# A windowed-attention FFN block: another order around the centring product, the mask by 64x64 tiles, the turned half in one operation, the norm limit on ScalarE

## The chip, the cores and the metric

The kernel runs on one core of a Trainium2 chip. The metric is the device time of one execution in microseconds; before the change three runs gave 1247.13, 1253.63 and 1258.52 us, median 1253.63 us.

## The reference, cut to what matters

A stream `x` of 2 x 1024 tokens by 128 channels goes through a linear-attention block, an FFN block, an RWKV block and the FFN block again. The change lies in the FFN block, which is called twice and holds two layers each time:

```python
def _layer(x, wqkv, qs, ksc, wo, lg, lb, w1, b1, w2, b2):
    q, k, v = split(shift_token(x) @ wqkv)          # 8 heads of 64
    q = l2norm(q) * qs; k = l2norm(k) * ksc          # t / clip(norm(t), 1e-12)
    q, k = rotary_xpos(q, k)   # q*cos*scale + rotate_half(q)*sin*scale
    o = local_attention(q, k, v)  # windows of 64: own and previous window
    # mask = (i < j) | (i > j + WINDOW) | (j == -1), softmax
    x = x + o @ wo
    h = shift_token(x)
    h = (h - mean(h)) / sqrt(var(h) + 1e-05) * lg + lb
    a, g = split(h @ w1 + b1)
    return x + (a * gelu(g)) @ w2 + b2
```

All tensors are float32; only the mask and the identity that carries it are bf16.

## The kernel before, in words

The function `ffn` cuts a layer into 8 tiles of 128 tokens, each for both batch entries (`b` 0 and 1), so that two layers are 16 tiles. It is a software pipeline written out by hand: one stage `g` works on four tiles at once, on1 on tile g (projection, norms, rotation), on2 on tile g-1 (rest of the queries and keys, scores, softmax, batch 0's values), on3 on tile g-2 (batch 1's values, output projection, residual, centring, variance) and on4 on tile g-3 (hidden layer, GELU, down projection, `give_out`). Stages 0 to 3 and 16 to 18 are written out, stages 4 to 15 are a hardware loop of six turns with two stages each. So there are 12 loop stages in a call and 24 in the kernel. In the loop, addresses that depend on the tile are computed in registers in front of the instruction that uses them.

Every engine executes its own list of calls `run(...)` in order; semaphores hold an instruction until its inputs are there. The lists are at lines 1148 to 1162 (TensorE), 1252 to 1266 (ScalarE), 1382 to 1397 (VectorE) and 1436 to 1442 (GpSimd). The pieces that the prediction follows:

- TensorE: `project` (L1023), `hidden` (L1133), `similar` (mask product L1035, then scores L1044 to L1048), `turn_p` (L1071, transposes of the probabilities), `down` (L1144), `attend` (L1091), `turn_qk` (L1059), `out_proj` (L1103), `take_mean_off` (L1113, the centring product), `variance` (L1118).
- `add_attention` on VectorE (L1348) adds the output projection to the residual stream, and two copies L948 and L949 write the shifted tile `h2` (`h` in the profile's rows), which the centring product reads. They go from SBUF to SBUF on 64 partitions each.
- `rotate` (L1309 to L1311): one product with the cosine table, two with the halves of the sine table. `norms` sums squares (L1318) and limits them from below (L1321) on VectorE; ScalarE takes logarithm and exponential (L1191, L1194). GpSimd adds the halves (`sum_halves`, L1419), multiplies with the norms (`scale_qk`, L1425), multiplies the probabilities with the inverse sums (`scale_probs`, L1432) and copies the next input tile (`take_in`, L948 and L949 on GpSimd). `take_in` waits for `y_done` of tile g-3's predecessor, and `project` of batch 0 waits for `take_in`.
- The mask is one table of 128 x 128 values for each tile; `similar` brings it into two PSUM banks with two 128 x 128 products of 512 columns, whose address is computed from the tile.

## Time and profile before

| | us |
|---|---|
| three runs, median | 1253.63 |
| profiled execution, device time | 1243.95 |
| its span, first to last instruction | 1242.1 |
| first projection of the first FFN call, start | 360.99 |
| last `give_out` of that call, end | 746.88 |

Over the whole span TensorE is busy 1083.4 us (87%), VectorE 877.1 us, ScalarE 797.3 us, GpSimd 564.7 us. The first FFN call fills the span from 361.0 to 746.9 us, and the second one has the same form. A timeline row gives the start, the length and the instruction, and at its end the engine's idle time before it and what ended it. A row that merges several records (x6) runs from the start of the first to the end of the last; matmuls follow each other before the one ahead has ended, so the time that a block takes is the distance to the start of the next block. A float32 matmul has two records.

### The profile page before, as it was taken

How to read it: one execution, taken by the hardware profiler on the slowest of the kernel's cores; microseconds unless marked ns; L12 is line 12 of the kernel's file. 1: busy time of each engine (PE TensorE's matmuls, PEld its weight loads, DVE VectorE, ACT ScalarE, POOL GpSimd, SP SyncE). 2: the span in 40 equal slices, each digit the busy share in tenths (PEclk: the TensorE clock that was granted, in tenths of full speed). 3: DMA queues.
4: the chain of work that ended last, by engine and by line, in shares of the span. 5: the costliest groups of instructions: out<-in, count | busy, mean ns of one | idle time of the engine just before them, and what ended most of it. 6: DMA issues, size and time to landing. Idle time of an engine off the chain costs nothing. (4 is left out here: it accounts for less than half of the span.)

```text
span 1242.1 us, 36075 instructions
## 1 busy us (share of the span) xinstructions
PE 1083.4 (87%) x12344; PEld 741.5 (60%) x12344; DVE 877.1 (71%) x1662; ACT 797.3 (64%) x2210; POOL 564.7 (45%) x425
## 2 busy tenths in 40 slices
PE   6869999989977999999999876456899999999986
PEld 3357775667724767667776652122677676776764
DVE  2747774777837888788788636665888788887843
ACT  5535554545535787787877755833687887878772
POOL 0134440534526656556565410333756565565630
PEclk9979999999989999999999998777999999999997
DMA  2794333133001100102010000000101001110001
GB/s 71 170 262 76 54 54 52 22 45 42 3 26 36 35 19 22 30 17 59 17 25 25 17 1 18 0 25 17 35 19 36 17 17 42 34 34 17 22 12 34
DMA packets 31252, 48.44 MB, mean 39 GB/s; under 512 B 4196, under 2 KB 19384, under 8 KB 30904
## 3 DMA queue, kind: packets, MB, share of 16 engines
q1 hardware_dynamic: 31160, 47.18, 17.2%
q8 instruction: 62, 1.02, 0.4%
q14 instruction: 30, 0.25, 0.1%
HBM read 23.05 MB, written 7.34 MB: 24 GB/s over the span
## 5 line engine op out<-in xcount | busy, mean ns | idle before, releaser
L1023 PE MATMUL bank<-wqkv,h 128*128 (+1 forms) x384 | 190.7, 635 | 19.1 <-DVE rot_b L1311 12.2
L1425 POOL TENSOR_TENSOR rot_a<-rot_b,qk_scale 128x1024 f32<-128x1024 f32 x64 | 121.7, 1902 | 155.6 <-ACT qk_scale L1194 155.3
L1204 ACT ACTIVATE prob<-bank,neg_max 128x128 f32<-128x128 f32 x512 | 179.6, 380 | 12.1 <-DVE neg_max L1327 11.8
L1419 POOL TENSOR_TENSOR rot_b<-rot_a,rot_b 128x1024 f32<-128x1024 f32 x64 | 151.0, 2359 | 46.9 <-DVE rot_b L1311 46.7
L1432 POOL TENSOR_TENSOR prob<-prob,p_inv 128x1024 f32<-128x1024 f32 x64 | 121.4, 1896 | 103.2 <-DVE p_inv L1333 103.2
L1023 PEld LDWEIGHTS bank<-wqkv,h 128*128 128x128 f32 x384 | 73.5, 200 | 95.8 <-issue 77.6
L427 POOL TENSOR_TENSOR feat_k<-x_ext 128x504 f32<-128x504 f32 x56 | 66.6, 1188 | 131.3 <-PE bank L652 131.2
L1204 ACT ACTIVATION_READ_ACCUMULATOR prob<-bank,neg_max 128x1 f32 x512 | 112.6, 220 | 0.0
L1133 PE MATMUL bank<-hn,w 128*128 128x256 f32 (+1 forms) x384 | 95.9, 403 | 11.3 <-DVE hn L1361 6.6
L788 DVE SCALAR_TENSOR_TENSOR sq_diag<-sq,square 128x512 f32<-128x512 f32 x64 | 64.7, 1011 | 49.3 <-ACT sq L756 48.5
L740 ACT ACTIVATE f_main<-bank,square 128x512 f32<-128x512 f32 x56 | 38.5, 687 | 91.6 <-PE bank L664 91.6
L1186 ACT ACTIVATE qk_sq<-bank 128x512 f32<-128x512 f32 x128 | 72.3, 630 | 36.8 <-PE bank L1023 29.6
L1133 PEld LDWEIGHTS bank<-hn,w 128*128 128x128 f32 (+1 forms) x384 | 71.7, 189 | 40.4 <-issue 18.2
L1309 DVE TENSOR_TENSOR rot_a<-bank,rot 128x512 f32<-128x512 f32 x128 | 88.1, 688 | 7.6 <-issue 5.2
L1212 ACT ACTIVATE c_sq<-bank 128x256 f32<-128x256 f32 x32 | 12.3, 383 | 117.8 <-PE bank L1113 117.8
L920 ACT ACT_TABLE_LOAD x64 | 82.1, 1283 | 1.1
L1327 DVE TENSOR_REDUCE neg_max<-bank 128x4 f32<-128x512 f32 x128 | 81.8, 680 | 1.3 <-PE bank L1048 1.3
L1295 DVE COPY v_nat<-bank 128x512 f32<-128x512 f32 x64 | 43.8, 685 | 51.2 <-PE bank L1023 51.2
L1318 DVE TENSOR_REDUCE ss<-qk_sq 128x16 f32<-128x1024 f32 x64 | 77.5, 1210 | 0.0
L1046 PE MATMUL bank<-kT,qT 64*64 64x128 f32 x1024 | 75.7, 280 | 0.0
L1044 PEld LDWEIGHTS bank<-kT,qT 64*64 64x64 f32 x1024 | 59.0, 133 | 27.4 <-issue 27.4
L1059 PE MATMUL bank<-square,rot_a 128*128 128x128 f32 x512 | 70.6, 281 | 4.1 <-POOL rot_a L1425 3.5
(162 smaller groups left out, 2835.6 us busy)
## 6 DMA issues: line engine op xcount, KB each, us to landing
v_mix<-v_nat SPq DMA_DIRECT2D x64, 256.0 KB, 3.5
parts_dram<-part SPq DMA_DIRECT2D x16, 384.0 KB, 6.5
q_stack<-parts_dram SPq DMA_DIRECT2D x48, 128.0 KB, 4.6
k_stack<-parts_dram SPq DMA_DIRECT2D x48, 128.0 KB, 7.5
rot<-in_rot SPq DMA_DIRECT2D x2, 1024.0 KB, 13.3
wqkv<-in_wqkv SPq DMA_DIRECT2D x1, 1536.0 KB, 17.0
w<-in_w SPq DMA_DIRECT2D x4, 341.0 KB, 3.2
x_tok<-in_x SPq DMA_DIRECT2D x4, 256.0 KB, 3.9
```

The costliest lines, as they stand in the source:

```text
L920: f(*args)
L1023: last = pe.matmul(bank[:, :], h[:, par, b, :], wqkv_flat[:, bass.ds(layer1 + k * INNER, INNER)], start=True, stop=True)
L1046: pe.matmul(bank[WIN:P, o:o + P], q[rows, WIN:P], k_[rows, 0:P], start=False, stop=True, skip_group_check=True)
L1133: last = pe.matmul(hid_bank[c][0:m, k * BP:(k + 1) * BP], w1[:, k * HID + c0:k * HID + c0 + m], hn[:, :], start=True, stop=True, skip_grou ...
L1186: act.activation(qk_sq[:, k * INNER:(k + 1) * INNER], qk_bank[k][:, :], ACT.Square)\
L1204: last = act.activation(prob[:, b, hd, :], sim_bank[half][:, hh * P:(hh + 1) * P], ACT.Exp, bias=neg_max[:, b, half, hh:hh + 1], accum_out ...
L1309: dve.tensor_tensor(ra, x, tab(k, 0, DH), ALU.mult)
L1318: dve.tensor_reduce(ss[:, b, 0, :], qk_sq[:, :].rearrange("p (h d) -> p h d", d=DH), AX.X, ALU.add).then_inc(S["ss_in"], 1)
L1327: dve.tensor_reduce(neg_max[:, b, half, :], sim_bank[half][:, :].rearrange("p (h n) -> p h n", n=P), AX.X, ALU.max, negate=True).then_inc( ...
L1419: pool.tensor_tensor(rot_b[:, b, :], rot_a[:, b, :], rot_b[:, b, :], ALU.add)\
L1425: pool.tensor_tensor(rot_a[:, b, :].rearrange("p (h d) -> p h d", d=DH), rot_b[:, b, :].rearrange("p (h d) -> p h d", d=DH), qk_scale[:, b ...
L1432: pool.tensor_tensor(prob[:, b], prob[:, b], p_inv[:, b, :].unsqueeze(2).to_broadcast([P, HEADS, P]), ALU.mult)\
```

## The change

1. The lists are put in another order on all four engines. On TensorE `down` goes from behind `turn_p(1)` to behind the centring product; batch 0's `turn_p` goes ahead of the centring product; batch 1's projection is split, with its first two thirds ahead of `turn_p(1)`. On VectorE `add_attention` goes ahead of both rotations of batch 1, `give_out` goes from the middle of the stage to its end, behind both. On ScalarE `square_qk(1)` goes behind `copy_qk(1)`, `copy_qk(0)` ahead of `softmax(1)`.
2. The mask product is done as four 64 x 64 tiles of 512 columns instead of two of 128 x 128. Three of the four quarters are the same for all tiles; the fourth is copied by GpSimd (`edge`) into a small buffer `upper` in each stage. The waits of `similar` are taken before the last matmul of the block ahead.
3. The turned half of the rotation is one product over 512 columns with the two halves of each head exchanged, instead of two of 256.
4. The lower limit of the squared norms is a Relu on ScalarE, with the limit added back in the logarithm, instead of an operation of VectorE.
5. Waits: `attend(0)` now waits for `y_done` of tile g-3, before `attend(1)` did.

```diff
@@ -62,10 +63,8 @@
     none = np.full((WIN, WIN), NEG)
-    mask = np.zeros((P, NT, P), np.float32)
-    for t in range(NT):
-        mask[:WIN, t] = np.concatenate([own, prev if t else none], axis=1)
-        mask[WIN:, t] = np.concatenate([prev, own], axis=1)
+    mask = np.concatenate([none, *([prev] * (NT - 1)), own, prev, own], axis=1)
+    mask = np.concatenate([mask, mask], axis=0)
@@ -861,6 +862,8 @@
         y1 = s("y1", [P, B, 1 + N])
+        upper = s("upper", [P, 2, P], BF16)
+        lower = mask[:, (NT + 1) * WIN:(NT + 3) * WIN]
@@ -1025,17 +1028,21 @@
-        def similar(b):
-            t = g2 % NT
+        def wait_similar(b):
+            w(pe, "edge_in", g2 + 1)
...
             w(pe, "k_out", 2 * g2 + b + 1)
-            off = t * P
             w(pe, "exp_done", 4 * g2 + 2 * b)
+        def similar(b):
+            if not (on4 if b == 0 else on3):
+                wait_similar(b)
             for half in range(2):
-                pe.matmul(sim_bank[half][:, :].rearrange("p (h n) -> p h n", h=4), identB[:, :],
-                          mask.rearrange("p t n -> p (t n)")[:, bass.ds(off, P)].unsqueeze(1)
-                          .to_broadcast([P, 4, P]),
-                          start=True, stop=False, skip_group_check=True)
+                rows = slice(half * WIN, half * WIN + WIN)
+                for to, limits in ((slice(0, WIN), upper[rows, par2, :]), (slice(WIN, P), lower[rows, :])):
+                    pe.matmul(sim_bank[half][to, :].rearrange("p (h n) -> p h n", h=4),
+                              identB[rows, rows], limits.unsqueeze(1).to_broadcast([WIN, 4, P]),
+                              start=True, stop=False, skip_group_check=True)
@@ -1076,12 +1083,12 @@
             mixed(pe, m, slot)
-            if b == 0:
+            if b == 1:
+                w(pe, "o_out_0", m + 1)
+            elif on4:
+                at_least(pe, y_done, G0 + g4 + 1)
+            else:
                 w(pe, "mid_done", m)
-            else:
-                w(pe, "o_out_0", m + 1)
-                if on4:
-                    at_least(pe, y_done, G0 + g4 + 1)
@@ -1100,6 +1107,8 @@
             for c in range(INNER // P):
+                if c == INNER // P - 1 and on2:
+                    wait_similar(1)
@@ -1130,6 +1139,8 @@
             for k in range(2):
+                if k == 1 and c == HORDER[-1] and on2:
+                    wait_similar(0)
@@ -1138,8 +1149,7 @@
             pe.wait_ge(S["ld_w2"], (g4 // NT + (2 * call + 1)) * 32)
-            w(pe, "mid_done", g4 + 1)
-            w(pe, "o_out_0", cap(g4 + 2, NG))
+            w(pe, "mid_done", cap(g4 + 2, NG))
@@ -1148,15 +1158,15 @@
         run(on1, (project, 0))
         run(on4, *((hidden, c) for c in HORDER))
         run(on2, (similar, 0))
+        run(on1, (project, 1, (0, 1)))
         run(on3, (turn_p, 1, g - 2))
-        run(on4, (down,))
-        run(on1, (project, 1))
+        run(on1, (project, 1, (2,)))
         run(on3, (attend, 1, g - 2, par))
         run(on2, (turn_qk, 1, g - 1))
         run(on3, (out_proj,))
-        run(on2, (similar, 1))
+        run(on2, (similar, 1), (turn_p, 0, g - 1))
         run(on3, (take_mean_off,))
-        run(on2, (turn_p, 0, g - 1))
+        run(on4, (down,))
         run(on3, (variance,))
         run(on1, (turn_qk, 0, g))
         run(on2, (attend, 0, g - 1, 1 - par))
@@ -1187,8 +1197,12 @@
         def norms(b, g):
+            w(act, "ss_in", 2 * g + b + 1)
+            act.activation(ss[:, b, 1, :], ss[:, b, 0, :], ACT.Relu, bias=eps_col[:, 3:4])\
+                .then_inc(S["ss_clipped"], 1)
             w(act, "ss_clipped", 2 * g + b + 1)
-            act.activation(ss[:, b, 2, :], ss[:, b, 1, :], ACT.Ln, scale=SS_SHIFT).then_inc(S["ss_log"], 1)
+            act.activation(ss[:, b, 2, :], ss[:, b, 1, :], ACT.Ln, scale=SS_SHIFT,
+                           bias=eps_col[:, 4:5]).then_inc(S["ss_log"], 1)
@@ -1250,20 +1264,18 @@
                 .then_inc(S["o_out_0"], 1)
...
         run(on1, (square_qk, 0))
-        run(on4, (act.preload_act_table_set, GELU_SET), (gelu, 0), (gelu, 1), (gelu, 2))
-        run(on3, (copy_o,))
-        run(on4, (act.preload_act_table_set, EXP_SET))
+        run(on4, (act.preload_act_table_set, GELU_SET), (gelu, 0), (gelu, 1), (gelu, 2),
+            (act.preload_act_table_set, EXP_SET))
         run(on2, (norms, 1, g - 1))
-        run(on3, (copy_p, 1, g - 2))
+        run(on3, (copy_o,), (copy_p, 1, g - 2))
         run(on2, (softmax, 0, (0, 1)))
-        run(on1, (square_qk, 1))
         run(on2, (copy_qk, 1, g - 1, 1 - par))
-        run(on1, (norms, 0, g))
+        run(on1, (square_qk, 1), (norms, 0, g))
         run(on3, (square_centred,))
         run(on2, (copy_p, 0, g - 1))
         run(on3, (inverse_std,))
+        run(on1, (copy_qk, 0, g, par))
         run(on2, (softmax, 1, (0, 1)))
-        run(on1, (copy_qk, 0, g, par))
...
     normalise(act)
     slots(act, stage)
@@ -1299,16 +1311,16 @@
             x = qk_bank[k][:, :].rearrange("p (h d) -> p h d", d=DH)
+            x_turned = qk_bank[k][:, :].rearrange("p (h t d) -> p h t d", t=2, d=DH // 2)[:, :, ::-1, :]
...
             rb = rot_b[:, b, k * INNER:(k + 1) * INNER].rearrange("p (h d) -> p h d", d=DH)
-            HF = DH // 2
-            def tab(i, lo, hi):
-                return rot_flat[:, bass.ds(tab1 + (i * NT * DH + lo), hi - lo)]\
-                    .unsqueeze(1).to_broadcast([P, HEADS, hi - lo])
-            dve.tensor_tensor(ra, x, tab(k, 0, DH), ALU.mult)
-            dve.tensor_tensor(rb[:, :, 0:HF], x[:, :, HF:DH], tab(2 + k, 0, HF), ALU.mult)
-            last = dve.tensor_tensor(rb[:, :, HF:DH], x[:, :, 0:HF], tab(2 + k, HF, DH), ALU.mult)
+            def tab(i):
+                return rot_flat[:, bass.ds(tab1 + i * NT * DH, DH)].unsqueeze(1)\
+                    .to_broadcast([P, HEADS, DH])
+            dve.tensor_tensor(ra, x, tab(k), ALU.mult)
+            last = dve.tensor_tensor(rb.rearrange("p h (t d) -> p h t d", t=2), x_turned,
+                                     tab(2 + k).rearrange("p h (t d) -> p h t d", t=2), ALU.mult)
@@ -1317,9 +1329,6 @@
                               AX.X, ALU.add).then_inc(S["ss_in"], 1)
-            w(dve, "ss_in", 2 * g + b + 1)
-            dve.tensor_scalar(ss[:, b, 1, :], ss[:, b, 0, :], 1e-24, None, ALU.max)\
-                .then_inc(S["ss_clipped"], 1)
@@ -1381,22 +1390,24 @@
         run(on4, (normalise_mid,))
         run(on2, (norms, 1, g - 1))
+        run(on1, (copy_values, 0))
         run(on3, (invert_sums, 1, g - 2))
-        run(on1, (copy_values, 0), (rotate, 0, 0))
+        run(on1, (rotate, 0, 0), (rotate, 0, 1))
         run(on4, (gate, 0), (gate, 1), (gate, 2))
-        run(on1, (rotate, 0, 1))
         run(on2, (maxima, 0))
-        run(on4, (give_out,))
         run(on3, (copy_p, 1, g - 2))
         run(on1, (norms, 0, g))
+        run(on3, (copy_o,))
         run(on2, (invert_sums, 0, g - 1))
-        run(on3, (copy_o,))
-        run(on1, (copy_values, 1), (rotate, 1, 0))
+        run(on1, (copy_values, 1))
         run(on3, (add_attention,))
+        run(on1, (rotate, 1, 0))
+        run(on2, (copy_p, 0, g - 1))
         run(on1, (rotate, 1, 1))
-        run(on2, (copy_p, 0, g - 1), (maxima, 1))
+        run(on4, (give_out,))
+        run(on2, (maxima, 1))
     normalise(dve)
-    dve.wait_ge(S["set_up"], 3 * (call + 1))
+    dve.wait_ge(S["set_up"], 4 * (call + 1))
     dve.wait_ge(tab_done, 6 * DEPTH)
     slots(dve, stage)
@@ -1404,6 +1415,16 @@
     def stage(g, par, on1, on2, on3, on4):
+        if on2:
+            g2, par2 = g - 1, 1 - par
+            own_t = known(pool, g2 % NT * WIN)
+        def edge():
+            w(pool, "sim_done", 4 * g2 - 4)
+            pool.wait_ge(S["set_up"], 4 * (call + 1))
+            pool.tensor_copy(upper[:, par2, WIN:P], mask[:, bass.ds(own_t, WIN)])\
+                .then_inc(S["edge_in"], 1)
@@ -1434,7 +1455,7 @@
         run(on1, (take_in,))
-        run(on2, (sum_halves, 1, g - 1))
+        run(on2, (edge,), (sum_halves, 1, g - 1))
@@ -1445,7 +1466,10 @@
     pool.memset(y1[:, :, 0:1], 0.0).then_inc(S["set_up"], 1)
-    pool.wait_ge(S["set_up"], 3 * (call + 1))
+    pool.wait_ge(ld_tab, 16 * (3 + 2 * DEPTH))
+    pool.tensor_copy(upper[:, :, 0:WIN], mask[:, NT * WIN:(NT + 1) * WIN].unsqueeze(1)
+                     .to_broadcast([P, 2, WIN])).then_inc(S["set_up"], 1)
+    pool.wait_ge(S["set_up"], 4 * (call + 1))
```

What the reordering does to VectorE is seen around `add_attention` in the loop. These are the rows from the first rotation of batch 1 to the first copy of `h2` (`h_0`), before the change:

```order
L1309 TENSOR_TENSOR rot_a<-bank,rot 128x512
L1310 ISA x2
L1310 TENSOR_TENSOR rot_b<-bank,rot 128x8x32
L1311 ISA x2
L1311 TENSOR_TENSOR rot_b<-bank,rot 128x8x32
L97 ISA
L1348 ISA x3
L1348 TENSOR_TENSOR y_0<-y,bank 128x2x128
L97 ISA x2
L948 ISA
L948 REGISTER_ALU
L948 COPY h_0<-y_0 64x256
```

And after the change, from the copy of batch 1's values on, at the same place in the loop:

```order
L1307 COPY v_nat<-bank 128x512
L96 ISA
L1357 ISA x3
L1357 TENSOR_TENSOR y_0<-y,bank 128x2x128
L96 ISA x2
L951 ISA
L951 REGISTER_ALU
L951 COPY h_0<-y_0 64x256
L952 ISA
L952 REGISTER_ALU
L952 COPY h_0<-y_0 64x256
```

The addition and the copies now stand ahead of both rotations of batch 1; ISA and REGISTER_ALU rows are register and wait instructions. On TensorE the centring product (L1113 before, L1122 after) stood right behind the scores; these are the rows from there on, before the change:

```order
L1048 MATMUL bank<-kT,qT 64x64
L97 ISA x2
L1113 MATMUL bank<-h_0,square 128x256
L97 ISA x3
L1071 MATMUL bank<-square,prob 128x128 x4
L97 ISA x2
L1071 MATMUL bank<-square,prob 128x128 x4
L97 ISA
L1118 MATMUL bank<-c_sq,square 128x256
```

And after it:

```order
L1055 MATMUL bank<-kT,qT 64x64
L96 ISA x3
L1078 MATMUL bank<-square,prob 128x128 x4
L96 ISA x2
L1078 MATMUL bank<-square,prob 128x128 x4
L96 ISA x2
L1122 MATMUL bank<-h_0,square 128x256
L96 ISA
L1151 ISA
L96 ISA
L1154 MATMUL bank<-hid,w_0 128x256 x3
```

The transposes of the probabilities now lie ahead of the centring product, and the down projection between it and the variance product.

## Rows read from the trace of the kernel before

**Rows 1.** Windows of one loop stage: us, then busy time of each engine (instructions), PEclk, DMA share, GB/s

```profile
480.85:502.85 22.00, 21.41 (x239) 15.38 (x239) 18.10 (x36) 17.20 (x56) 13.10 (x8) 1.00 0.09 24
```

**Rows 2.** Timeline of that stage, TensorE: start, us, engine, line, operation, [idle before <-releaser]

```profile
480.85 2.84 PE L1023 MATMUL bank<-wqkv,h 128*128 x6
...
483.52 2.75 PE L1133 MATMUL bank<-hn,w 128*128 128x256 f32 x12
...
486.11 0.59 PE L1035 MATMUL bank<-mask,identB 128*128 x2
...
487.77 1.09 PE L1071 MATMUL bank<-square,prob 128*128 128x128 f32 x8
...
488.69 1.46 PE L1144 MATMUL bank<-hid,w 128*128 128x256 f32 x6
...
490.00 2.74 PE L1023 MATMUL bank<-wqkv,h 128*128 x6
...
492.66 0.34 PE L1091 MATMUL bank<-probT,v_mix 128*64 128x64 f32 x4
...
493.75 1.09 PE L1059 MATMUL bank<-square,rot_a 128*128 128x128 f32 x8
...
494.68 1.93 PE L1103 MATMUL bank<-oT,wo 128*128 128x256 f32 x8
...
496.44 0.59 PE L1035 MATMUL bank<-mask,identB 128*128 x2
...
498.75 0.69 PE L1113 MATMUL bank<-h,square 128*128 128x256 f32 x2 [0.59 <-DVE h L949]
...
499.29 1.04 PE L1071 MATMUL bank<-square,prob 128*128 128x128 f32 x8
```

**Rows 3.** The same timeline, ScalarE

```profile
489.46 0.57 ACT L1235 COPY probT<-bank 128x512 f32<-128x512 f32 x1
...
489.93 0.37 ACT L1204 ACTIVATE prob<-bank,neg_max 128x128 f32<-128x128 f32 x1
...
493.15 1.09 ACT L1186 ACTIVATE qk_sq<-bank 128x512 f32<-128x512 f32 x2 [0.31 <-DVE ss L1318]
...
494.54 0.58 ACT L1225 COPY qT<-bank 128x512 f32<-128x512 f32 x1 [0.30 <-PE bank L1059]
...
495.50 0.23 ACT L1191 ACTIVATE ss<-ss 128x16 f32<-128x16 f32 x1
...
495.85 0.31 ACT L1194 ACTIVATE qk_scale<-ss,eps_col 128x16 f32<-128x16 f32 x1
...
500.03 0.58 ACT L1235 COPY probT<-bank 128x512 f32<-128x512 f32 x1
```

**Rows 4.** The same timeline, VectorE

```profile
480.86 0.41 DVE L1361 TENSOR_SCALAR hn<-normed,cols 128x256 f32<-128x256 f32 x1 [0.42 <-DVE normed L1358]
...
497.08 0.42 DVE L1348 TENSOR_TENSOR y<-y,bank 128x256 f32 x1 [0.35 <-issue]
...
497.90 0.38 DVE L948 COPY h<-y 64x256 f32 x1 [0.40 <-DVE y L1348]
...
498.31 0.29 DVE L949 COPY h<-y 64x256 f32 x1
...
498.72 0.69 DVE L1309 TENSOR_TENSOR rot_a<-bank,rot 128x512 f32<-128x512 f32 x1
...
499.33 0.41 DVE L1310 TENSOR_TENSOR rot_b<-bank,rot 128x256 f32<-128x256 f32 x1
```

**Rows 5.** The same timeline, GpSimd

```profile
496.23 1.90 POOL L1425 TENSOR_TENSOR rot_a<-rot_b,qk_scale 128x1024 f32<-128x1024 f32 x1 [0.27 <-ACT qk_scale L1194]
...
498.43 0.42 POOL L948 COPY h<-y 64x256 f32 x1 [0.30 <-POOL rot_a L1425]
```

**Rows 6.** Timeline of an earlier stage, VectorE and GpSimd

```profile
408.31 1.90 POOL L1425 TENSOR_TENSOR rot_a<-rot_b,qk_scale 128x1024 f32<-128x1024 f32 x1 [0.45 <-ACT qk_scale L1194]
...
409.37 0.99 DVE L948 COPY h<-y 64x256 f32<-64x256 f32 x1
```

More of the change, by code:

```diff
@@ L33 @@
 SS_SHIFT = 65536.0
+SS_MIN = 1e-24
 F32 = mybir.dt.float32
@@ L111, in build @@
         cols = sb("cols", [P, COLS])
-        eps_col = sb("eps_col", [P, 3])
+        eps_col = sb("eps_col", [P, 5])
         ln_sqr = sb("ln_sqr", [P, 2, CH])
@@ L116, in build @@
         wqkv = sb("wqkv", [P, DEPTH, 3 * INNER])
-        mask = sb("mask", [P, NT, P], BF16)
+        mask = sb("mask", [P, (NT + 3) * WIN], BF16)
         rot = sb("rot", [P, DEPTH, 4, NT, DH])
@@ L222, in load_tables @@
             sp.dma_start(rot[:, 1], t_in["rot"]).then_inc(ld_tab, 16)
-            sp.dma_start(mask[:, :, :], t_in["mask"]).then_inc(ld_tab, 16)
+            sp.dma_start(mask[:, :], t_in["mask"]).then_inc(ld_tab, 16)
             for l in range(DEPTH):
@@ L233, in set_constants @@
             pool.memset(eps_col[:, 2:3], 1.0).then_inc(set_up, 1)
+            pool.memset(eps_col[:, 3:4], -SS_MIN).then_inc(set_up, 1)
+            pool.memset(eps_col[:, 4:5], SS_MIN * SS_SHIFT).then_inc(set_up, 1)
             pool.memset(y0[:, :, 0:1], 0.0).then_inc(set_up, 1)
@@ L255, in copy_input @@
         def copy_input(act):
-            act.wait_ge(set_up, 4)
+            act.wait_ge(set_up, 6)
             for c in range(NCH):
@@ L842, in ffn_sems @@
 def ffn_sems(sem):
-    names = """ld_wo ld_w1 ld_w2 set_up h_in qk_done qkv_done qk_squared v_out v_mixed_0 v_mixed_1 ss_in ss_clipped ss_log
+    names = """ld_wo ld_w1 ld_w2 set_up edge_in h_in qk_done qkv_done qk_squared v_out v_mixed_0 v_mixed_1 ss_in ss_clipped ss_log
         qk_inv qk_rotated qk_summed qk_normed qk_turned q_out k_out sim_done max_done exp_done sum_inv p_normed
@@ L933, in w @@
             at_least(eng, S[name], total)
-        PER = dict(h_in=2, qk_done=4, qkv_done=2, qk_squared=4, v_out=2, v_mixed_0=16, v_mixed_1=16, ss_in=2, ss_clipped=2, ss_log=2,
+        PER = dict(edge_in=1, h_in=2, qk_done=4, qkv_done=2, qk_squared=4, v_out=2, v_mixed_0=16, v_mixed_1=16, ss_in=2, ss_clipped=2, ss_log=2,
                    qk_inv=2, qk_rotated=2, qk_summed=2, qk_normed=2, qk_turned=4, q_out=2, k_out=2, sim_done=4,
@@ L1166, in _ @@
                 pe.wait_ge(ld_tab, 16 * (3 + 2 * DEPTH))
-                pe.wait_ge(S["set_up"], 3 * (call + 1))
+                pe.wait_ge(S["set_up"], 4 * (call + 1))
                 slots(pe, stage)
```

## The prediction

> **What bounds the kernel now.** I began with the windows of one loop stage of the FFN block, from the start of one `project(0)` to the next. It takes 22.00 us, of which TensorE is busy 21.4, VectorE 18.1, ScalarE 17.2, GpSimd 13.1, at a granted clock of 1.00, which is TensorE's upper level [rows 1]. There are 24 such stages, some 530 of the 1242 us, and the change touches little else. TensorE's timeline comes next: block follows block, and the one hole is 0.59 us before the centring product at 498.75, ended by the copies that write `h2` [rows 2]. So TensorE is the bound, and what it loses it loses at that place. Then I read ScalarE, VectorE and GpSimd in the same stage, because a shorter TensorE list meets the next chain soon: the reader is to see there when the copies of `h2` start and what GpSimd is doing then [rows 3 to 5].
>
> **TensorE's own list.** Distances between block starts [rows 2]: `project(0)` 2.67, `hidden` 2.59, mask and scores 1.66, `turn_p(1)` 0.92, `down` 1.31, `project(1)` 2.66, `attend(1)` 1.09, `turn_qk(1)` 0.93, `out_proj` 1.76. Two edits act on it. The hole goes if `h2` is in time, since `turn_p(0)`, which cost 0.92 for the other batch, is now ahead of the centring product: up to -0.6. The mask product: two matmuls of 512 columns, x2 in 0.59 us, a record of some 0.38 and so a distance of some 0.2 [rows 2]. Four tiles on four quadrants could stream their 512 columns at the same time, which leaves one such distance: -0.2 for each `similar`, at worst 0 (all four overlap in pairs only) and, if none overlaps, +0.4. I take -0.22, twice: the scores behind it, of 64x64 tiles themselves, take less than their columns in a row would. The Trainium skill (TensorEngine Tiling, Key Properties) says that tiles execute loads and matmuls independently, and that a change of tiling mode drains the engine; by it the lower price holds, and the drain only moves ahead of the mask. Together: 22.0 - 0.6 - 0.44 = 20.95 us, if no other engine is late.
>
> The moved waits of `similar` cost nothing if keys are ready before the last matmul of `out_proj`. `down` moves behind the centring product, so `variance` waits no more for the square. The split projection has the same matmuls.
>
> **The small edits.** VectorE: the limit goes and two products become one, which I price like the cosine product, 0.61 from start to start (498.72 to 499.33) [rows 4], against twice a record of 0.41; about 0.1 less each, four times a stage. At worst a strided read makes it 0.1 more. VectorE has 3.9 us free in a stage, so none of this is gained by itself. ScalarE: Relu costs like the logarithm, which takes 0.35 with its wait (495.50 to 495.85) [rows 3]; two a stage. It lies on the path below. GpSimd: `edge`, 64 columns, at most the 0.42 of the copy of 256 [rows 5], at least nothing; it stands before `sum_halves(1)`, and that has room.
>
> **Where the step that decides lies.** Moving `down` (1.31) away makes `out_proj` and with it `h2` earlier, but not ScalarE's chain to GpSimd's `scale_qk(0)`. I count both from the start of `turn_p(1)`, T.
>
> Copies of `h2`: `turn_p` 0.92, last third of the projection 0.89, `attend` 1.09, `turn_qk` 0.93, `out_proj` 1.76 [rows 2] = 5.59; to the addition 0.64 (496.44 to 497.08), to the first copy 0.82 (497.08 to 497.90) [rows 2, 4]. First copy at T + 7.05, 0.29 long, the second at T + 7.38.
>
> `scale_qk(0)`: transposes to the copy on ScalarE 0.74 (499.29 to 500.03) [rows 2, 3], copy 0.47, softmax 2.8 to 2.9 (489.93 to 493.15 less the 0.31 idle), the two copies of queries and keys 0.96, squares 1.1, Relu 0.35, logarithm 0.35, exponential to GpSimd 0.38 [rows 3, 5]. Sum 7.2.
>
> So GpSimd's 1.90 us operation asks to start between the two copies. Before, it started at 496.23 and the copy at 497.90: the copy met only the operation's last 0.23 us and took 0.38, not 0.29 [rows 4, 5]. What a full meeting costs is seen in an earlier stage: GpSimd's operation of 1.90 us at 408.31 ends at 410.21, and the copy issued at 409.37 took 0.99, to 410.36, 0.15 behind it [rows 6]. The copy did nothing until GpSimd was through. The Trainium skill (SBUF — State Buffer, Who interferes with whom) says that a VectorE operation in a two-port mode and a GpSimd operation lock each other out for a whole instruction, the first to issue going first; by that rule, the trace agrees.
>
> My forecast is that they meet: GpSimd gets the port at T + 7.34, when the first copy ends, holds it to 9.24, the second copy ends at 9.4 instead of 7.7. (If GpSimd is first, both wait, with the same end.) What is queued behind it on VectorE: `rotate(1,0)` starts 0.12 later at 9.5 and takes 2 x 0.61, `copy_p(0)` of the same width 0.61, `rotate(1,1)` 1.22, then `give_out` 0.45 (like the 0.42 of the addition [rows 4]): 13.0. On it hangs `take_in` on GpSimd, 0.30 to start and 2 x 0.45 [rows 5]: 14.2; 0.1 to `project(0)`: 14.3. From there to the next T: 2.67 + 2.59 + 1.44 + 1.77 = 8.47. **A stage of 22.8 us**, against 22.05 (TensorE is then idle 1.8 us, before the centring product and before `project(0)`). That is +0.75 in 24 stages, +18. `give_out`, which was in the middle of the stage and hid `take_in` fully, is what makes VectorE's delay TensorE's. With the mask at its two prices and the rotation 0.1 either way, the stage is 22.5 to 23.1.
>
> Outside the loop (written-out stages, where the addition and copy follow without register work, and the tails) I take -3: a mask product less here and there, and a limit less; bounds -8 and +3. Sum: 1243.95 + 18 - 3 = 1259 on the profiled execution. That one ran 9.7 us under the median of the runs, 1253.63, so **1268** on the median's scale.
>
> **Rivals.**
> - *The copies slip through.* If `scale_qk(0)` is ready only after the second copy has started (T + 7.38), GpSimd waits 0.3 us and nothing is lost. My margin is 0.2 us in two sums of 7 us each, so this decides by little: ScalarE being 0.2 later, from its square or the softmax, is enough. Then the second copy ends at 7.7, and the cycle is 22.8 - 1.7 = 21.1 us, just over TensorE's own 20.95. -0.95 x 24 = -23, -3 outside: 1218, or **1228**. Against it: ScalarE waits for `turn_p(1)` in the new order, so that its delay from before does not carry over, and a TensorE that waits for keys only makes the copies later.
> - *The affine product meets GpSimd too.* `hn` (L1361) will lie 0.7 us into the stage, where `sum_halves(1)` (2.4 us) now runs. It took 0.41 for 256 columns, the copies 0.29 for as many, so it is not the fast form, and no row shows it under a GpSimd operation [rows 4]. If it is held like the copies, VectorE loses 1.8 more, of which some 1.2 reach TensorE: 24.0 us, about **1298**. The same page of the Trainium skill lists tensor_scalar among the operations that can take the shared ports; its rule would give this case, the 0.41 speaks against it.
> - *The tile products do not overlap:* +0.4 twice on top of the forecast: 23.5 us, about **1286**.
> - *They meet, but later work absorbs most of it,* or in some stages only: within 1% of before, about 1255.
>
> **How the numbers follow.** Forecast 0.62, slipping through 0.22, affine 0.06, no overlap 0.04, absorbed 0.06. The forecast's own range is 1258 to 1280. The bound of 1% is 12.5 us, about what a measurement of this kernel can tell. The forecast is +15 with 6 to either side, so about 0.38 of its chance lies under +12.5: same is 0.24 + 0.06 = 0.30; slower 0.38 + 0.06 + 0.04 = 0.48; faster 0.22. The range for 8 in 10 reaches from the slipped case to the forecast's top and a spread of runs: 1225 to 1285.
>
> **What would show it.** In the profile after: `h2`'s second copy (or the first) 1.9 us long or more in the loop, ending 0.15 behind `scale_qk(0)`; a hole of over 1 us before the centring product, where there was 0.59; `project(0)` waiting for `take_in`'s copies; a stage near 22.8. I am wrong if the copies are 0.29 long and the stage is near 21; wrong on tiles if the four mask products take over 0.6 us; wrong on the affine product if it lasts over 1 us. If the copies meet and the stage is still 22.0, the chain from `give_out` to `project(0)` is the step that missed.

## The result: 1299.95 us against 1252.99 us

The changed kernel's median is 1299.95 us (1294.93 to 1303.74), that of the kernel before 1252.99 us: a ratio of 1.038, 95% interval 1.034 to 1.042. The forecast was 1268 us in a range of 1225 to 1285, so the sign was right and the time lies outside. The rival in which the affine product meets GpSimd, priced at 1298 us and given a chance of 0.06, is what happened, on top of the forecast mechanism.

### The profile page after: what moved, and what is told of

Same layout as the page of the kernel before. It is cut to its first block and busy times, and to the rows that moved or that the text cites. A ratio compares the mean times of both kernels' runs of the same rounds, so it can differ in the third digit from the quotient of the medians.

```text
span 1302.0 us, 36026 instructions
## 1 busy us (share of the span) xinstructions
PE 1092.8 (84%) x12472; PEld 739.3 (57%) x12472; DVE 914.3 (70%) x1470; ACT 813.2 (62%) x2274; POOL 567.9 (44%) x461
## 5 line engine op out<-in xcount | busy, mean ns | idle before, releaser
L1026 PE MATMUL bank<-wqkv,h 128*128 (+1 forms) x384 | 200.9, 651 | 38.7 <-DVE rot_b L1322 22.6
L1026 PEld LDWEIGHTS bank<-wqkv,h 128*128 128x128 f32 x384 | 69.9, 201 | 103.9 <-issue 86.0
L1218 ACT ACTIVATION_READ_ACCUMULATOR prob<-bank,neg_max 128x1 f32 x512 | 119.4, 233 | 0.0
L1144 PEld LDWEIGHTS bank<-hn,w 128*128 128x128 f32 (+1 forms) x384 | 67.6, 182 | 52.1 <-issue 30.5
L1322 DVE TENSOR_TENSOR rot_b<-bank,rot 128x512 f32<-128x512 f32 x128 | 87.1, 680 | 0.1
L1330 DVE TENSOR_REDUCE ss<-qk_sq 128x16 f32<-128x1024 f32 x64 | 77.3, 1207 | 0.0
L1098 PE MATMUL bank<-probT,v_mix 128*64 128x64 f32 x1024 | 66.3, 228 | 10.6 <-ACT probT L1249 7.3
L1112 PE MATMUL bank<-oT,wo 128*128 128x256 f32 x256 | 72.2, 411 | 3.1 <-DVE oT L1351 1.8
L1098 PEld LDWEIGHTS bank<-probT,v_mix 128*64 128x64 f32 x1024 | 51.9, 137 | 40.2 <-issue 20.5
```

The costliest lines, as they stand in the source:

```text
L1026: last = pe.matmul(bank[:, :], h[:, par, b, :], wqkv_flat[:, bass.ds(layer1 + k * INNER, INNER)], start=True, stop=True)
L1098: last = pe.matmul(m_bank[sub * DH:(sub + 1) * DH, pr * P + half * WIN:pr * P + (half + 1) * WIN], vals[:, slot, b, hd * DH:(hd + 1) * DH] ...
L1144: last = pe.matmul(hid_bank[c][0:m, k * BP:(k + 1) * BP], w1[:, k * HID + c0:k * HID + c0 + m], hn[:, :], start=True, stop=True, skip_grou ...
L1218: last = act.activation(prob[:, b, hd, :], sim_bank[half][:, hh * P:(hh + 1) * P], ACT.Exp, bias=neg_max[:, b, half, hh:hh + 1], accum_out ...
L1322: last = dve.tensor_tensor(rb.rearrange("p h (t d) -> p h t d", t=2), x_turned, tab(2 + k).rearrange("p h (t d) -> p h t d", t=2), ALU.mult)
L1330: dve.tensor_reduce(ss[:, b, 0, :], qk_sq[:, :].rearrange("p (h d) -> p h d", d=DH), AX.X, ALU.add).then_inc(S["ss_in"], 1)
```

## The profile after

The profiled execution's span is 1302.0 us, 59.9 us more than before. A loop stage was 22.03 us (the distance between the starts of two affine products, median over the loop) and is now 24.23 us; 24 times 2.20 is 53 us. The rest comes from two stretches that the edits leave alone but for the setting up of `upper`: the one ahead of the first FFN call took 361.0 us at a granted clock of 0.98 before and 365.7 us at 0.96 now, the one between the two calls 106.0 us at 0.81 and 110.5 us at 0.77. Together they add 9 us, and the FFN calls outside their loop stages are 2 to 3 us shorter. In the executions shown further down the stretch between the calls took 104.4 to 111.6 us. So what follows compares stages; a total can differ by some 10 us for this reason alone.

Windows of one loop stage, from one `project(0)` to the next; the columns are those of [rows 1]:

```profile
515.11:539.33 24.22, 21.65 (x243) 15.15 (x243) 20.25 (x30) 17.70 (x59) 13.20 (x9) 1.00 0.09 22
```

TensorE's clock is full, its own work has hardly changed, and VectorE is 2.15 us busier although it has six instructions fewer. The timeline of VectorE in that stage shows where:

```profile
515.36 2.50 DVE L1370 TENSOR_SCALAR hn<-normed,cols 128x256 f32<-128x256 f32 x1 [0.40 <-DVE normed L1367]
517.79 1.21 DVE L1330 TENSOR_REDUCE ss<-qk_sq 128x16 f32<-128x1024 f32 x1
...
520.70 0.68 DVE L1322 TENSOR_TENSOR rot_b<-bank,rot 128x512 f32<-128x512 f32 x1
...
526.28 1.21 DVE L1330 TENSOR_REDUCE ss<-qk_sq 128x16 f32<-128x1024 f32 x1
...
531.97 1.95 DVE L951 COPY h<-y 64x256 f32 x1 [0.41 <-DVE y L1357]
533.95 0.29 DVE L952 COPY h<-y 64x256 f32 x1
...
537.27 0.48 DVE L1387 SCALAR_TENSOR_TENSOR y<-bank,cols,y 128x256 f32 x1
```

and GpSimd's timeline:

```profile
515.17 0.24 POOL L1425 COPY upper<-mask 128x64 bf16 x1 [0.38 <-POOL h L952]
515.37 2.35 POOL L1440 TENSOR_TENSOR rot_b<-rot_a,rot_b 128x1024 f32<-128x1024 f32 x1
...
519.78 1.90 POOL L1453 TENSOR_TENSOR prob<-prob,p_inv 128x1024 f32<-128x1024 f32 x1 [2.06 <-DVE p_inv L1342]
...
525.18 1.90 POOL L1446 TENSOR_TENSOR rot_a<-rot_b,qk_scale 128x1024 f32<-128x1024 f32 x1 [3.51 <-ACT qk_scale L1208]
...
531.87 1.90 POOL L1446 TENSOR_TENSOR rot_a<-rot_b,qk_scale 128x1024 f32<-128x1024 f32 x1 [0.61 <-ACT qk_scale L1208]
...
538.18 0.39 POOL L951 COPY h<-y 64x256 f32 x1 [4.41 <-DVE y L1387]
```

Two VectorE operations are held. The copy of `h2` issued at 531.97 ends at 533.92, and GpSimd's `scale_qk(0)` ends at 533.77: 0.15 us earlier, as in [rows 6]. The affine product `hn`, 0.41 us long in [rows 4], is issued at 515.36 and ends at 517.86, 0.14 us behind `sum_halves(1)`. This holds in every loop stage: the copy takes 1.92 to 1.96 us, `hn` 2.43 to 2.51. The rotations, which read PSUM, keep their 0.68 us under GpSimd (520.70), and the sum of squares (L1330), with one input from SBUF, keeps its 1.21 us (526.28). What TensorE makes of it, in its timeline:

```profile
515.11 2.84 PE L1026 MATMUL bank<-wqkv,h 128*128 x6 [0.47 <-POOL h L952]
518.31 2.85 PE L1144 MATMUL bank<-hn,w 128*128 128x256 f32 x12 [0.36 <-issue]
521.09 0.40 PE L1043 MATMUL bank<-upper,identB 64*64 64x512 bf16 x1
...
521.33 0.22 PE L1051 MATMUL bank<-kT,qT 64*64 64x64 f32 x1
...
522.78 1.98 PE L1026 MATMUL bank<-wqkv,h 128*128 x4 [0.30 <-DVE rot_b L1322]
524.60 1.04 PE L1078 MATMUL bank<-square,prob 128*128 128x128 f32 x8
...
530.59 0.40 PE L1043 MATMUL bank<-upper,identB 64*64 64x512 bf16 x1
...
534.39 0.69 PE L1122 MATMUL bank<-h,square 128*128 128x256 f32 x2 [1.39 <-DVE h L952]
534.92 1.46 PE L1154 MATMUL bank<-hid,w 128*128 128x256 f32 x6
...
539.33 0.69 PE L1026 MATMUL bank<-wqkv,h 128*128 x1 [0.37 <-POOL h L952]
```

It waits 1.39 us for `h2`, then for `take_in` behind the late `give_out`, then for `hn` (0.36 us before the hidden layer; this row puts it down to issue, that of the next stage, 0.44 us, to `hn`), and then for the rotation, which the affine product has made late (0.30 us before `project(1)`).

## The experiments

A stage is given as the mean of both calls' medians. The ratio is to the kernel before, run on the same chip.

| kernel | stage, us | median, us | ratio (95%) |
|---|---|---|---|
| before | 22.03 | 1252.99 | |
| changed | 24.23 | 1299.95 | 1.038 (1.034 to 1.042) |
| e1: `hn` free | 23.07 | 1273.11 | 1.020 (1.014 to 1.026) |
| e2: `h2` free | 22.87 | 1264.56 | 1.014 (1.009 to 1.019) |
| e3: both free | 21.71 | 1234.04 | 0.992 (0.988 to 0.995) |
| e4: old order, small edits | 22.25 | 1253.72 | 1.004 (1.000 to 1.007) |
| e5: new order alone | 23.77 | 1288.46 | 1.033 (1.026 to 1.039) |
| e6: e4, `h2` free | 22.23 | 1244.64 | 0.996 (0.992 to 0.999) |
| e7: `hn` free, copies on ScalarE | 21.36 | 1230.17 | 0.983 (0.977 to 0.989) |
| e8: e3, `give_out` ahead | 21.69 | 1227.29 | 0.981 (0.976 to 0.987) |
| e9: `hn` with two tensors | 24.38 | 1303.71 | 1.044 (1.039 to 1.050) |
| e10: `edge` behind | 23.85 | 1280.21 | 1.026 (1.020 to 1.032) |
| e11: e7, `down` first | 22.31 | 1251.15 | 1.003 (1.000 to 1.006) |
| e12: e3, constants | 21.75 | 1228.04 | 0.983 (0.978 to 0.988) |

**The two holds, one by one and together.** In e1 and e2 GpSimd waits until VectorE's operation is through; e3 has both waits. The theory to be told apart: the holds reach TensorE, the order as such is slower, or GpSimd loses what VectorE gains.

```diff
 def sum_halves(b, g):
     w(pool, "qk_rotated", 2 * g + b + 1)
+    if b == 1 and on4:                        # e1, e3
+        w(pool, "affine", g - 1)
 def scale_qk(b, g):
     w(pool, "qk_inv", 2 * g + b + 1)
+    if b == 0 and on3:                        # e2, e3
+        w(pool, "h2_in", 2 * g - 2)
```

> The changed kernel with one wait more on GpSimd: sum_halves(1) starts only when the affine product hn (L1370) is through. Theory A (two VectorE operations are held by GpSimd, and each hold reaches TensorE): hn falls from 2.50 us to 0.41, the way from project(0) to turn_p(1) from 9.49 to about 8.5 us, the h2 copies stay held; a loop stage 23.2 to 23.4 us instead of 24.25, profiled about 1277 us (range 1270 to 1285). Rival B (the order itself is slower: give_out at the end, then take_in, then project(0); the holds lie in spare time of VectorE): hn is 0.41 but the stage stays within 0.2 us of 24.25, 1297 to 1302 us. Rival C (what VectorE gains GpSimd loses: sum_halves(1) starts 0.5 us later and scale_probs(1) is late for turn_p(1)): TensorE waits before turn_p(1), stage 24.0 or more.

> The changed kernel with one wait more on GpSimd: scale_qk(0) starts only when both copies of h2 are written. Theory A: both copies take about 0.3 us, the hole before the centring product closes (1.39 us to at most 0.1), give_out and project(0) come 1.5 to 1.7 us earlier, scale_qk(0) starts 0.8 us later and turn_qk(0) still has it in time; hn stays held at 2.4 us. Stage 22.5 to 22.8 us, profiled about 1262 us (range 1255 to 1270). Rival B: stage within 0.2 us of 24.25. Rival C: turn_qk(0) now waits for scale_qk(0) by 0.5 us or more, stage above 23.2.

> The changed kernel with both waits of GpSimd: sum_halves(1) behind hn, scale_qk(0) behind the copies of h2. Theory A: the two gains add, stage 21.3 to 21.6 us, profiled 1232 to 1240 us, 1 to 2% faster than the kernel before. Rival B: no change against the changed kernel, about 1300 us. Rival C: GpSimd, delayed twice, becomes what TensorE waits for: stage above 22.2 us, no faster than the kernel before.

All three came out as theory A had it; the stages of 23.07, 22.87 and 21.71 us lie 0.07 to 0.13 us outside its ranges. Timeline of e1, VectorE and GpSimd:

```profile
575.51 0.41 DVE L1370 TENSOR_SCALAR hn<-normed,cols 128x256 f32<-128x256 f32 x1 [0.41 <-DVE normed L1367]
...
576.00 2.36 POOL L1442 TENSOR_TENSOR rot_b<-rot_a,rot_b 128x1024 f32<-128x1024 f32 x1 [0.52 <-DVE hn L1370]
```

Freeing `hn` gives 1.16 us a stage, freeing `h2` 1.36, both together 2.52: the two add exactly, so each was on the cycle by itself. GpSimd pays nothing that TensorE sees: `scale_qk(0)` starts 0.7 us behind the first copy and `turn_qk(0)` has it in time. The same changed order is then 0.8% faster than the kernel before instead of 3.8% slower.

**Which part of the change does it.** e4 puts the order back on TensorE, ScalarE and VectorE (with the waits of `attend` and `down`) and keeps the small edits; e5 is the opposite, the kernel before with the new order and its waits.

```diff
 e4, against the changed kernel (VectorE, middle of the list)
-run(on3, (add_attention,))
-run(on1, (rotate, 1, 0))
-run(on2, (copy_p, 0, g - 1))
-run(on1, (rotate, 1, 1))
-run(on4, (give_out,))
-run(on2, (maxima, 1))
+run(on1, (copy_values, 1), (rotate, 1, 0))
+run(on3, (add_attention,))
+run(on1, (rotate, 1, 1))
+run(on2, (copy_p, 0, g - 1), (maxima, 1))
 ...
```

> The changed kernel with the order of the lists put back on TensorE, ScalarE and VectorE (down ahead of project(1), attend(1) waiting for y_done, give_out in the middle); mask tiles, edge, single product for the turned half and the limit on ScalarE stay. Theory A (the loss is the order's, by the two holds): hn 0.41, first copy of h2 at most 0.4; mask and scores take 1.32 us instead of 1.66, twice, so the stage is 21.4 to 21.7 us, profiled 1227 to 1236 us. Rival D (the small edits cost: the Relu lengthens ScalarE's chain to GpSimd twice by 0.4 us, edge delays sum_halves(1)): stage 22.05 or more, 1243 us or more.

> The kernel before with the new order of the lists and its waits alone; mask as 128x128 products, two half products in the rotation and the norm limit on VectorE stay as before. Theory A (the order alone brings both holds): hn about 2.4 us, an h2 copy 1.9 us or a little less, and nothing of the small edits' gain (mask and scores 1.66 instead of 1.32 us, twice): stage 24.6 to 25.3 us, profiled 1310 to 1328 us. Rival D (the small edits carry a good part of the loss): under 1290 us.

Both missed. e4 gave 22.25 us a stage, not 21.4 to 21.7. `hn` is free there, but the hold on `h2` has grown. Its timeline, GpSimd, VectorE and TensorE:

```profile
516.71 1.90 POOL L1447 TENSOR_TENSOR rot_a<-rot_b,qk_scale 128x1024 f32<-128x1024 f32 x1 [0.30 <-ACT qk_scale L1209]
...
517.94 0.82 DVE L951 COPY h<-y 64x256 f32 x1 [0.39 <-DVE y L1360]
...
519.23 0.69 PE L1122 MATMUL bank<-h,square 128*128 128x256 f32 x2 [1.27 <-DVE h L952]
```

Counted from the start of `turn_p(1)`, the copy is issued as before, at 10.14 us for 10.13, and `scale_qk(0)` starts 0.43 us later, at 8.90 for 8.47. Most of that is the Relu on ScalarE's chain (0.35 us), so that they meet for 0.67 us where they met for 0.23 in [rows 5]; the hole before the centring product is 1.27 us against 0.59. It has grown by 0.68 us, as much as the tiles gave, twice 0.34 us, and the stage is 0.22 us longer than before still: `out_proj` takes 0.1 us of it, the rest was not followed.

e5 was less slow than expected, 1288 us for 1310 or more. It has the hold of `hn`, 2.0 to 2.1 us long without `edge`, but that of `h2` only in part: with the limit still on VectorE, `scale_qk(0)` is ready 6.87 us behind `turn_p(1)` instead of 7.27, the first copy takes 0.73 to 0.75 us, and there is no hole before the centring product. A third hold stands in its place. The norm limit of batch 0 takes 1.16 to 1.32 us in every loop stage, under GpSimd's `sum_halves(0)`; the free one takes 0.17. VectorE's copy `oT` starts directly behind it, and `out_proj` waits 0.74 to 0.88 us for that copy. Timeline of e5, GpSimd, VectorE and TensorE:

```profile
614.52 2.36 POOL L1418 TENSOR_TENSOR rot_b<-rot_a,rot_b 128x1024 f32<-128x1024 f32 x1
...
615.61 1.30 DVE L1318 TENSOR_SCALAR ss<-ss 128x16 f32<-128x16 f32 x1
616.83 0.68 DVE L1339 COPY oT<-bank 128x512 f32<-128x512 f32 x1
...
620.87 0.73 DVE L948 COPY h<-y 64x256 f32 x1 [0.41 <-DVE y L1345]
...
617.56 0.70 PE L1103 MATMUL bank<-oT,wo 128*128 128x256 f32 x2 [0.88 <-DVE oT L1339]
```

The order alone carries 1.74 of the 2.20 us, and the small edits add 0.46 on top of it instead of giving something back. But the two sums are not made of the same holds: the order alone has `hn` and the limit held, and the small edits take the limit off VectorE and bring the full hold of `h2`. What the hold of the limit costs by itself, no run shows.

**The same hold in the old order.** e6 is e4 with the wait of e2.

> The old order with the small edits (as e4_old_order), and scale_qk(0) on GpSimd starts only when both copies of h2 are written. In e4_old_order the first copy took 0.82 us under scale_qk(0) and the hole before the centring product was 1.27 us, against 0.59 before the change. Theory A (the hold ate what the mask tiles gave): copy 0.29, hole 0.7 to 0.8, stage 21.6 to 21.8 us against 22.25, profiled 1233 to 1239 us. Rival C (take_in and sum_halves(1), which follow scale_qk(0) on GpSimd, come 0.8 us later and stop project(0)): stage 22.2 or more, 1247 us or more.

Missed again. The copies take 0.29 us and the hole shrinks to 0.72 to 0.84, but the stage is 22.23 us, as in e4, because the hold has moved to the affine product, which was free in e4. Timeline of e6, GpSimd and VectorE:

```profile
585.31 1.90 POOL L1449 TENSOR_TENSOR rot_a<-rot_b,qk_scale 128x1024 f32<-128x1024 f32 x1 [2.33 <-DVE h L952]
...
588.94 2.35 POOL L1441 TENSOR_TENSOR rot_b<-rot_a,rot_b 128x1024 f32<-128x1024 f32 x1
...
589.60 1.84 DVE L1373 TENSOR_SCALAR hn<-normed,cols 128x256 f32<-128x256 f32 x1 [0.40 <-DVE normed L1370]
```

`scale_qk(0)` starts later, `take_in`, `edge` and `sum_halves(1)` follow behind it, and `sum_halves(1)` now runs when `hn` comes. `turn_p(1)` now starts 7.01 us behind `hn` instead of 6.56: 0.45 us, about what the hole gave back. Rival C had the right cause and the wrong victim: `project(0)` doesn't wait, but `turn_p(1)` by up to 0.3 us and `down` by 0.1, since VectorE's gate comes late behind the held product.

**Another engine for the copies.** e7 has the wait of e1, and ScalarE makes both copies, in the gap ahead of the square; VectorE's copies are taken out, which the diff below leaves out.

```diff
+def copy_h2():                                # ScalarE
+    w(act, "mid_done", g3 + 1)
+    w(act, "centred", g3)
+    act.copy(h2[0:D // 2], y1[0:D // 2, :, bass.ds(at3 + 1, P)]).then_inc(S["h2_in"], 1)
+    act.copy(h2[D // 2:D], y1[D // 2:D, :, bass.ds(at3, P)]).then_inc(S["h2_in"], 1)
-run(on3, (square_centred,))
+run(on3, (copy_h2,), (square_centred,))
```

> The changed kernel with sum_halves(1) behind hn, and both copies of h2 made by ScalarE, which is idle there for 1.9 to 3.5 us, so that scale_qk(0) needs no wait. Theory A: the copies take about 0.4 us each whatever GpSimd does, VectorE starts rotate(1) 0.9 us earlier than in e3_both_free and give_out comes 0.6 us earlier; the waits of attend(0) (0.34) and project(0) (0.38 and more) shrink: stage 21.0 to 21.3 us, profiled 1212 to 1222 us. Rival: down, not VectorE's list, sets give_out: stage as e3_both_free, 21.7 us and 1231 us. Rival E (ScalarE is held by GpSimd too): a copy takes 1.9 us, stage 23 us or more.

Timeline of e7, ScalarE and GpSimd, then the next wait on VectorE:

```profile
603.39 0.41 ACT L1227 COPY h<-y 64x256 f32 x1
603.82 0.40 ACT L1228 COPY h<-y 64x256 f32 x1
...
603.36 1.90 POOL L1452 TENSOR_TENSOR rot_a<-rot_b,qk_scale 128x1024 f32<-128x1024 f32 x1 [0.79 <-ACT qk_scale L1209]
...
607.03 0.48 DVE L1391 SCALAR_TENSOR_TENSOR y<-bank,cols,y 128x256 f32 x1 [0.61 <-PE bank L1154]
```

ScalarE copies in 0.41 us right through `scale_qk(0)`, and in 0.41 where GpSimd does nothing (709.00): it is not held. The stage is 21.36 us, just above the expected 21.0 to 21.3, because `give_out` now waits 0.61 us for `down`: the wait that the rival named, at a smaller price. The profiled execution took 1235.59 us for 1212 to 1222, and 110.5 us of it lie between the calls, near the upper end of what that stretch takes. By the medians e7 is 1.7% faster than the kernel before.

**`give_out` first.** e8 is e3 with `give_out` ahead of `rotate(1,1)`.

> As e3_both_free, with give_out ahead of rotate(1,1) on VectorE. Theory A (behind the holds the next wait is give_out, then take_in, then project(0)): give_out 0.4 to 0.7 us earlier, stage 21.1 to 21.5 us, profiled 1217 to 1227 us against 1231. Rival: VectorE stands idle before give_out until down is through, rotate(1,1) is late and project(0) waits for it instead: 21.7 us or more, 1231 us or more.

The rival came: `give_out` waits 0.65 us for `down`, and `project(0)` waits 0.33 us for the rotation in one of two stages and still 0.42 us for `take_in` in the other. The stage is the same as in e3 (21.69 for 21.71). Its median of 1227.29 us is below that of e3, 1234.04, while the stages and the times of the two profiled executions are nearly equal (1233.51 and 1232.66 us); e3 and e8 ran on different chips, and the runs don't show a cause for that difference.

**What form is held.** e9 writes `hn` in another form at the same place, e12 takes the gain and bias columns out of it, so that its layer norm is not the reference's.

```diff
 e9
-dve.tensor_scalar(hn, normed, cols[.., col_g], cols[.., col_b], ALU.mult, ALU.add)
+dve.scalar_tensor_tensor(hn, normed, cols[.., col_g], cols[.., col_b].to_broadcast([P, BP]), ALU.mult, ALU.add)
 e12 (with the waits of e3)
+dve.tensor_scalar(hn, normed, 1.25, 0.125, ALU.mult, ALU.add)
```

> The changed kernel with the affine product hn in another form at the same place: scalar_tensor_tensor, whose second tensor is the bias column broadcast over 256 columns, instead of tensor_scalar with two columns. No wait is added, both h2 copies and sum_halves(1) stay as they are. Theory F (only the two-port forms of copy and tensor_scalar are held): hn 0.41 to 0.5 us under sum_halves(1), stage as e1_affine_free, 23.1 us, profiled about 1273 us. Theory G (any VectorE operation with two inputs from SBUF is held as well, as the Trainium skill, SBUF — State Buffer, Who interferes with whom, says of a GpSimd instruction that reads SBUF): hn 2.4 us or more, stage 24.2 to 24.4, about 1302 us.

> As e3_both_free, but hn multiplies with 1.25 and adds 0.125 instead of the gain and bias columns, so the layer norm's affine part is not that of the reference. It asks why the free affine product takes 0.41 us for 256 columns where a copy of as many takes 0.29. If the columns are what costs (the operation streams as fast as the copy): hn 0.27 to 0.30 us. If the affine product streams at half the copy's rate: 0.41 us. The stage stays 21.6 to 21.7 us either way, profiled about 1231 us.

Timelines of e9 (GpSimd, VectorE):

```profile
587.04 2.34 POOL L1441 TENSOR_TENSOR rot_b<-rot_a,rot_b 128x1024 f32<-128x1024 f32 x1
...
587.10 2.57 DVE L1370 SCALAR_TENSOR_TENSOR hn<-normed,cols 128x256 f32<-128x256 f32 x1 [0.40 <-DVE normed L1367]
```

and of e12 (VectorE):

```profile
566.95 0.29 DVE L1370 TENSOR_SCALAR hn<-normed 128x256 f32<-128x256 f32 x1
```

Theory G holds: an operation with two inputs from SBUF, here the bias column read as a second tensor, is held as long. The Trainium skill (SBUF — State Buffer, Who interferes with whom) lists both kinds; by its list, the trace agrees. The free affine product with constants takes 0.29 us, as the copy of 256 elements on 64 partitions in [rows 4]: the 0.12 us more in 0.41 are the reading of gain and bias, not a slower form.

**The place of `edge`.** In e10 it stands behind `sum_halves(1)`.

```diff
-run(on2, (edge,), (sum_halves, 1, g - 1))
+run(on2, (sum_halves, 1, g - 1), (edge,))
```

> The changed kernel with edge behind sum_halves(1) on GpSimd instead of ahead of it. Theory A (the end of the hold is the end of GpSimd's operation, so what delays sum_halves(1) delays hn): sum_halves(1) starts 0.4 us earlier, hn takes 2.0 to 2.1 us instead of 2.43 to 2.50, stage 23.8 to 23.9 us against 24.24, profiled 1290 to 1294 us. Rival: the stage is set by the h2 hold alone and hn's length has slack: stage unchanged.

The stage is 23.85 us, as expected, with `hn` at 2.04 to 2.12 us. An operation of 0.24 us, for whose own result TensorE is never seen to wait, cost 0.38 us a stage, by pushing the one behind it further over `hn`. The profiled span fell by 24.4 us, more than the 9 of the stages: 7.7 lie in the two stretches without an edit (363.2 and 105.3 us here), the rest in the calls outside the loop stages, and was not followed.

**A last step that failed.** e11 is e7 with `down` ahead of the centring product, `turn_qk(0)` ahead of the variance product, and `copy_qk(0)` ahead of `inverse_std` on ScalarE.

> As e7_copies_on_scalar (sum_halves(1) behind hn, copies of h2 on ScalarE), with down ahead of the centring product and turn_qk(0) ahead of the variance product on TensorE, copy_qk(0) ahead of inverse_std on ScalarE. In e7_copies_on_scalar give_out waited 0.61 us for down and project(0) 0.34 us for take_in. Theory A: give_out 0.5 us earlier, both waits of TensorE gone, it runs through its own list: stage 20.9 to 21.1 us against 21.35, profiled 1218 to 1228 us. Rival H (variance comes 0.9 us later, so inverse_std, softmax(1) and square_qk(0) on ScalarE, and project(1) waits for the rotation): stage 21.3 us or more.

It took back 0.95 us a stage. Timeline of e11, TensorE and ScalarE:

```profile
614.93 1.09 PE L1066 MATMUL bank<-square,rot_a 128*128 128x128 f32 x8 [1.13 <-ACT probT L1256]
...
613.93 0.38 ACT L1233 ACTIVATE c_sq<-bank 128x256 f32<-128x256 f32 x1 [2.13 <-PE bank L1122]
614.21 0.58 ACT L1256 COPY probT<-bank 128x512 f32<-128x512 f32 x1
```

`turn_qk(0)` needs the bank that `copy_p(0)` empties, and on ScalarE that copy stands behind the square, which waits for the centring product that was moved back. Neither theory had named this wait; the order on ScalarE would have had to move too. Rival H's mechanism is there too, VectorE waits 2.27 us for the inverse deviation; which of the two sets the 22.31 us, the run doesn't tell apart.

## Why the prediction was wrong, step by step

- **What bounds.** Half right: the hole before the centring product decides 1.36 us a stage (e2), but it is not the only place. The other 1.16 us (e1) are lost mostly before the hidden layer and before `project(1)`.
- **The meeting of `h2` and `scale_qk(0)`.** Right in place and size, with the order of issue the other way round. From `turn_p(1)` at 524.60 the first copy is issued at 7.37 us (forecast 7.05), `scale_qk(0)` starts at 7.27 (7.2), the copy takes 1.95 us, the hole is 1.39. The copy came 0.32 us later than forecast, so the margin against slipping through, put at 0.2 us, was wider; that error was luck for this step. The line that both orders of issue end alike was off by 0.24 us: GpSimd was first, both copies came behind it, and the second ended at 9.64 for 9.4.
- **The way from `give_out` to `project(0)`.** Right in kind: 14.73 us from `turn_p(1)` for 14.3, of which 0.24 is the second copy. `take_in` starts 0.43 us behind `give_out`, not 0.30.
- **The affine product: the step that failed.** The prediction read 0.41 us for 256 columns against the copy's 0.29 as a sign that `hn` is not of the form that GpSimd holds. e12 shows that the difference is the reading of gain and bias, and e1 that the hold cost 1.16 us a stage, near the 1.2 that the rival had been priced at. The prediction had named a length over 1 us as the sign of being wrong here; it is 2.4 to 2.5 us in every loop stage. The trace of before had a row that spoke against the inference and was not read: the norm limit, a tensor_scalar of 16 columns, took 0.83 us instead of 0.17 under `sum_halves(0)`, in every loop stage. Timeline of the kernel before, GpSimd and VectorE:

```profile
491.49 2.36 POOL L1419 TENSOR_TENSOR rot_b<-rot_a,rot_b 128x1024 f32<-128x1024 f32 x1
...
493.05 0.83 DVE L1321 TENSOR_SCALAR ss<-ss 128x16 f32<-128x16 f32 x1
```

  It ends 0.03 us behind GpSimd's operation. With that row the rival should have been the forecast: that `hn` meets `sum_halves(1)` had been worked out, if for 0.7 us into the stage, where it came at 0.25 (515.36 for 515.11).
- **`edge` at nothing to 0.42.** It cost 0.38 us a stage (e10), but as a shift of `sum_halves(1)`, which the sum didn't have.
- **The mask tiles.** The four products take 0.24 us to the first score (521.09 to 521.33), and mask and scores 1.32 us instead of 1.66: 0.34 us each for a forecast of 0.22. They overlap. No run has the tiles alone; in e4, with the old order, the hole grew by as much as they gave.
- **The moved waits of `similar` at nothing.** `out_proj` takes 2.15 us instead of 1.76: its last weights are loaded 0.43 us late, just behind the copy of the keys. It is part of why the copy of `h2` comes at 7.37. Whether it cost time was not tried; the copy was held until GpSimd's end anyway.
- **The other small edits.** The single product takes 0.60 us from start to start, the Relu 0.34 to the next function, as priced.
- **The sum.** Forecast stage 22.8, measured 24.23: 1.16 are the hold of `hn` with the share of `edge`, 0.24 the second copy; the 0.03 left are the difference of smaller terms, `take_in` later by 0.1 and the tiles cheaper than priced. Outside the loop stages the FFN calls changed by -2 to -3 us for a forecast of -3. One sum of the rivals is off: 0.4 twice on top of 22.8 is 23.6, not 23.5.

## What to carry to other kernels

When two engines share a port, read the trace for every operation that ever took longer than its kind and ask which operation of the other engine ended just before it; one such row names a class of instructions, not one line. After moving work on one engine, lay the whole list of the other over it: edits that looked free by themselves (a Relu, a tiny copy) moved one of the two by a few tenths of a microsecond, and the copy of 0.24 us cost 0.38 us a stage. With the limit off VectorE its hold was gone (1.16 to 1.32 us in e5), and `scale_qk(0)`, which then started 0.4 us later, met the copy of `h2` in full. A wait that puts the long operation behind the short one on purpose can be cheaper than no wait: two waits on GpSimd turned 3.8% slower into 0.8% faster, and giving the short copies to an engine that isn't held made it 1.7%.

## What was unexpected of the hardware

- A VectorE operation issued at GpSimd's start was held for all of GpSimd's operation, even where its row begins 0.01 us earlier (515.36 and 515.37 in the profile after): 2.50 us instead of 0.41.
- Both classes are held alike: a copy or tensor_scalar from SBUF to SBUF, and an operation with two inputs from SBUF. The end of a held one lies 0.02 to 0.29 us behind the end of GpSimd's operation (0.03 for the limit, 0.14 for `hn`, 0.15 for the copy, 0.29 in e9). Operations that read PSUM kept their 0.68 us, the sum of squares with its one input from SBUF 1.21 us, and ScalarE's copies of the same tile 0.41 us.
- Freeing one hold in e6 made another of 1.8 us: the loss is a property of how two lists lie on each other, not of one instruction.
